# A five-round graph kernel: two dense units a chunk in round 0, and the quotient's intermediates of round 1 in PSUM

**Profiler page.** One profiled execution on the slowest core, in us unless ns is written; L12 is line 12 of the kernel. 1 busy time (PEld: TensorE's weight loads), 2 busy tenths in 40 slices (PEclk: granted clock), 3 DMA queues, 4 the chain that ended last, 5 costly groups with the idle time before them and its releaser, 6 DMA issues.

```text
span 2089.4 us, 27429 instructions
## 1 busy us (share of the span) xinstructions
PE 1222.2 (58%) x6275; PEld 1078.0 (52%) x6275; DVE 1559.8 (75%) x5391; ACT 1384.7 (66%) x4089; POOL 1418.2 (68%) x1391
## 2 busy tenths in 40 slices
PE   2445545454476676777776656666228665656562
PEld 2434545444354554667676645555127654545552
DVE  6878778777588888688887678888627867677674
ACT  1677887877666666578888688888725554545552
POOL 6777777776377777277774676665052777777776
PEclk9877777777555555566756555555566677777776
DMA  3556656564545545388877566665432323323221
GB/s 113 163 188 202 207 168 220 164 219 139 189 140 175 164 161 175 125 266 288 293 256 274 181 234 242 232 236 207 161 99 79 101 91 96 101 86 101 83 64 35
DMA packets 129307, 351.10 MB, mean 168 GB/s; under 512 B 32344, under 2 KB 36279, under 8 KB 129146
## 3 DMA queue, kind: packets, MB, share of 16 engines
q1 hardware_dynamic: 84970, 283.30, 37.8%
q0 software_dynamic: 44176, 66.06, 13.2%
HBM read 167.79 MB, written 182.91 MB: 168 GB/s over the span
## 4 chain that ended last, share of the span: by engine, by line
POOL 35%; ACT 17%; DVE 15%; issue 15%; PE 11%; DMA 6%; SPq 1%; DVEq 0%; POOLq 0%; ACTq 0%
POOL V L629 20%; POOL out_dram L664 10%; POOL XD L629 5%; DVE AG L1422 3%; PE bank L775 3%; PE bank L730 3%; ACT OT L1006 2%; PE bank L723 2%; ACT DY L979 2%; ACT space L1040 2%; ACT space L1132 2%; DVE din_st L1367 2%; DMA XD<-table 2%; ACT DXT L940 1%; ACT OT L1008 1%
## 5 line engine op out<-in xcount | busy, mean ns | idle before, releaser
L629 POOL DMA_INDIRECT V<-table,row_i x784 | 816.8, 1042 | 335.5 <-issue 251.4
L775 PE MATMUL bank<-w1x,DXT 97*128 97x96 f32 x1564 | 330.1, 383 | 160.2 <-ACT DSQ L953 113.0
L775 PEld LDWEIGHTS bank<-w1x,DXT 97*128 97x128 f32 x1564 | 313.0, 296 | 180.1 <-issue 146.6
L723 PE MATMUL bank<-ident,V 128*98 128x128 f32 (+1 forms) x392 | 92.3, 413 | 361.5 <-ACT plain_guess L1023 188.5
L922 ACT ACTIVATE XT<-bank 96x512 f32<-96x512 f32 (+1 forms) x246 | 143.6, 591 | 218.0 <-PE bank L723 217.0
L664 POOL DMA_INDIRECT out_dram<-OT,out_i x197 | 208.9, 1060 | 101.0 <-issue 59.4
L723 PEld LDWEIGHTS bank<-ident,V 128*98 128x98 f32 (+1 forms) x392 | 70.0, 193 | 375.5 <-ACT plain_guess L1023 196.4
L629 POOL DMA_INDIRECT V<-in_x,src_i x196 | 192.6, 983 | 64.8 <-issue 59.1
L629 POOL DMA_INDIRECT XD<-in_x,xd_i x197 | 192.5, 977 | 60.0 <-issue 59.7
L745 PE MATMUL bank<-ident,DX 128*96 128x128 f32 x782 | 189.4, 391 | 0.0
L1422 DVE SCALAR_TENSOR_TENSOR AG<-AG,keep_fwd,space 128x96 f32<-128x96 f32 (+1 forms) x392 | 144.9, 370 | 14.9
(11 more groups left out here) (243 smaller groups left out, 3218.7 us busy)
## 6 DMA issues: line engine op xcount, KB each, us to landing
DX<-in_x SPq DMA_DIRECT2D x39, 960.0 KB, 6.8
out_dram<-DY SPq DMA_DIRECT2D x39, 960.0 KB, 5.5
table<-space SPq DMA_DIRECT2D x96, 384.0 KB, 2.7
table<-OT SPq DMA_DIRECT2D x96, 384.0 KB, 4.5
XD<-table SPq DMA_DIRECT2D x96, 384.0 KB
sums<-AG SPq DMA_DIRECT2D x72, 384.0 KB
sums<-AG SPq DMA_DIRECT2D x24, 768.0 KB
V<-table,row_i POOLq DMA_INDIRECT x784
```

Source lines behind the costliest of these rows:

```text
L629: pool.indirect_dma_start(out=to[:, j, :], out_offset=None, in_=of, in_offset=bass.IndirectOffsetOnAxis(ap=indices[:, at + j:at + j + 1], ...
L723: last = pe.transpose(psT[k % 2][0:rows, j * P:(j + 1) * P], of[:, at + j, :], ident[:, :])
L775: last = pe.matmul(y_bank(k)[:, j * D:(j + 1) * D], DXT[d % 2][:, c * P:(c + 1) * P], w1x[0:D + 1, :], start=True, stop=True)
```

**Timings so far.**

| what | value |
|---|---|
| time, median of 3 runs | 2085.68 us (2085.56 to 2086.7) |
| the profiled execution: its own time, its span | 2091.19 us, 2089.4 us |
| busy share of the span | VectorE 75%, GpSimd 68%, ScalarE 66%, TensorE 58% |
| DMA, mean of the span | 168 GB/s |
| granted TensorE clock, mean | 0.67 |
| chain of work that ended last | GpSimd 35%, ScalarE 17%, VectorE 15%, issue 15%, TensorE 11%, DMA 6% |
| busy in 870 to 1150 us (round 2) | VectorE 234.7, ScalarE 230.3, TensorE 207.0, GpSimd 194.2 us |
| busy in 1800 to 2089 us (round 4) | VectorE 188.3, ScalarE 136.1, TensorE 159.2, GpSimd 217.5 us |
| first gather from a table (round 1) | 549.3 us |

**Task.**

```python
def _L0(x, W, b):    # mean of messages
    out = segment_sum(x[src] @ W + b, dst, N); return out / clip(deg, 1)[:, None]
def _L1(feat, W, b): # softmax over the edges of a destination, per feature
    m = relu(feat[src]) + 1e-7
    a = softmax_by_segment(m, dst); msg = segment_sum(a * m, dst, N)
    return (feat + msg) @ W + b
def _L2(x):          # two hops with self loops, normalised by degree
    h = x
    for _ in range(2): h = segment_sum(norm[:, None] * h[src2], dst2, N)
    return h
def _L3(x, edge_attr, Wq, bq, Wk, bk, We, be, Wv, bv):  # 8 heads of 12
    score = exp(clip((K[src] * Q[dst] / sqrt(12) * E).sum(-1), -5, 5))
    return segment_sum(V[src] * score, dst, N) / (segment_sum(score, dst, N) + 1e-6)
x = layernorm(x + _L0(x)); x = layernorm(x + _L1(x))
x = layernorm(x + _L2(x)); x = layernorm(x + _L3(x, edge_attr))
```

**Change tried.**

- `tick_table` gives two ticks to each chunk of round 0, 84 in place of 86 to round 2, and the rest, 61 in place of 83, to round 3.
- In round 0 TensorE and ScalarE take the first unit of a chunk at other places than the second; TensorE does the products of the first before the turn of the gathered rows.
- Squares of the dense products (DSQ) and HOP3 have three buffers in place of two.
- In round 1 the three intermediate results of the quotient lie in one tile over two PSUM banks, not in SBUF.
- In round 3 ScalarE scales the own rows of chunk n+1 before it waits for the root of chunk n-1, and ScalarE and VectorE do dense ticks before that root.
- In round 4 the gathered rows go to eight buffers (four more in the room of DX, which the dense work has left), the scatter follows seven chunks behind and not three, and M4 lies in DY.

```diff
     table, at = {}, 0
-    plan = [(0, [1] * (NCH - 1) + [0], 5), (1, [0] * NCH, 6), (2, spread(86, NCH - 2) + [0, 0], 6)]
+    plan = [(0, [2] * (NCH - 1) + [0], 5), (1, [0] * NCH, 6), (2, spread(84, NCH - 2) + [0, 0], 6)]
     left = TICKS - at_most(plan) - 6
...
         DY = [sb(f"DY{k}", [P, DC, D]) for k in range(3)]
-        DSQ = [sb(f"DSQ{k}", [P, G, D]) for k in range(2)]
+
+        V4 = V + [t[:, k:k + C, :] for t in DX for k in (0, C)]
+        DSQ = [sb(f"DSQ{k}", [P, G, D]) for k in range(3)]
         DXT = [sb(f"DXT{k}", [D + 1, DC * P]) for k in range(2)]
...
-        space = sb("space", [P, 11072])
+        space = sb("space", [P, 10520])
         place = [0]
...
         MM = [carve(C, D) for k in range(2)]
-        LZ, GZ, U2, U3, SQ1 = (carve(C, D) for _ in range(5))
+        LZ, GZ, SQ1 = (carve(C, D) for _ in range(3))
         MO = [carve(C, D, again=k == 0) for k in range(2)]
-        HOP, HOP3 = ([carve(C, D) for k in range(2)] for _ in range(2))
+        HOP, HOP3 = [carve(C, D) for k in range(2)], [carve(C, D) for k in range(3)]
         SQ3 = carve(C, D)
...
         XB = [carve(C, D) for k in range(2)]
-        M4 = [carve(C, W4) for k in range(2)]
+        M4 = [t[:, :, :].rearrange("p t d -> p (t d)")[:, 0:C * W4].rearrange("p (t d) -> p t d", d=W4) for t in DY[0:2]]
         XA = [carve(C, D) for k in range(2)]
...
-        bank = [ctx.enter_context(nc.psum_tensor(f"bank{i}", [P, 512], F32)) for i in range(8)]
+        bank = [ctx.enter_context(nc.psum_tensor(f"bank{i}", [P, 512], F32)) for i in range(6)]
+        both = ctx.enter_context(nc.psum_tensor("both", [P, 1024], F32))
+        bank += [both[:, 0:512], both[:, 512:1024]]
+
+        UP = both[:, 0:C * D].rearrange("p (t d) -> p t d", d=D)
         psT = [bank[0], bank[1]]
...
-        gv = Ring(sems("gv", 4), {r: real for r in ROUNDS})
+        gv = Ring(sems("gv", 4), {r: real for r in ROUNDS[:4]})
+        g4 = Ring(sems("g4", len(V4)), {4: real})
         gx = Ring(sems("gx", 4), {0: wide_of})
...
                 eng.wait_ge(ring.sem(r, n), ring.value(r, n))
+
+        def dense_stored(eng):
+            for k in range(3):
+                eng.wait_ge(d_stored[k], 16 * len(range(k, ND, 3)))
...
                     sources(n + 1)
+                store_rows(0, n - 2)
                 store_plain24(n - 2)
-                store_rows(0, n - 2)
                 store_plain1(n)
...
                         after(pool, run, r, n - 4)
-                    if r == 4 and has(n - 4):
-                        pool.wait_ge(turned, turns.no[4, n - 4, "v", len(groups(real(n - 4))) - 1] + 1)
-                    gather(V[gv.slot(r, n)], row_i, first_col(r, n), real(n), table[r], gv, r, n)
-                    if r == 4 and n == 3:
-                        for k in range(3):
-                            pool.wait_ge(d_stored[k], 16 * len(range(k, ND, 3)))
-                    if r == 4 and has(n - 3):
-                        scatter(n - 3)
-                if r == 4:
-                    scatter(LAST - 2)
-                ends(r)
-            scatter(LAST - 1)
-            scatter(LAST)
+                    if r < 4:
+                        gather(V[gv.slot(r, n)], row_i, first_col(r, n), real(n), table[r], gv, r, n)
+                        continue
+                    ahead = len(V4)
+                    if n == 4:
+                        pool.wait_ge(d_turned, UNITS)
+                        pool.wait_ge(d_arg, ND)
+                    if has(n - ahead):
+                        pool.wait_ge(turned, turns.no[4, n - ahead, "v", len(groups(real(n - ahead))) - 1] + 1)
+                    gather(V4[g4.slot(4, n)], row_i, first_col(4, n), real(n), table[4], g4, 4, n)
+                    if n == ahead - 1:
+                        dense_stored(pool)
+                    if has(n - ahead + 1):
+                        scatter(n - ahead + 1)
+                if r < 4:
+                    ends(r)
+            for n in range(LAST - len(V4) + 2, LAST - 2):
+                scatter(n)
+            ends(4)
+            for n in range(LAST - 2, NCH):
+                scatter(n)
...
             for n in range(NCH):
-                ticks = list(TICK[0, n])
-                for i in ticks:
+                first, second = TICK[0, n][:1], TICK[0, n][1:]
+                for i in first:
                     dense_std(i)
...
                 look_up(n, 1)
+                for i in first:
+                    dense_times(i)
                 after(pe, x1_root, 0, n)
                 turn(VX[gv.slot(0, n)], 0, n, "x", D + 2)
-                for i in ticks:
+                for i in first:
                     dense_turn(i)
...
                 messages(n)
+                for i in second:
+                    dense_turn(i)
                 look_up(n, 3)
-                for i in ticks:
+                for i in second:
+                    dense_std(i)
                     dense_times(i)
...
                 parts = groups(real(n))
-                landed(pe, gv, 4, n)
-                turn(V[gv.slot(4, n)], 4, n, "v")
+                landed(pe, g4, 4, n)
+                turn(V4[g4.slot(4, n)], 4, n, "v")
                 landed(pe, xe, 4, n)
...
                     act.activation(DY[d % 3][:, at:at + m, :], y, ACT.Copy)
-                    if k > 1:
-                        act.wait_ge(d_red, k - 1)
-                    act.activation(DSQ[k % 2][:, 0:m, :], y, ACT.Square,
+                    if k > 2:
+                        act.wait_ge(d_red, k - 2)
+                    act.activation(DSQ[k % 3][:, 0:m, :], y, ACT.Square,
                                    scale=(1 + EPS / 2) * float(D) ** -0.5).then_inc(d_sq, 1)
...
                         if r in (1, 3):
-                            row = psX[b][j // G][:, j % G * D:(j % G + 1) * D] if r == 1 else HOP3[b][:, j, :]
+                            row = psX[b][j // G][:, j % G * D:(j % G + 1) * D] if r == 1 else HOP3[n % 3][:, j, :]
                             last = act.activation(to, row, ACT.Copy, scale=scale)
...
                 ticks = list(TICK[0, n]) if has(n) else []
-                for i in ticks:
+                first, second = ticks[:1], ticks[1:]
+                for i in first:
                     dense_products(i)
+                    dense_stds(i)
                 normalise(0, n - 2)
...
                     plain_roots(n)
-                    for i in ticks:
-                        dense_stds(i)
+                    for i in first:
                         dense_turned(i)
                     evacuate(0, n, "x", real(n), D + 2)
+                    for i in second:
+                        dense_products(i)
                     plain_rows1(n)
                     evacuate_yz(n)
+                    for i in second:
+                        dense_turned(i)
                     after(act, arg, 0, n - 1)
...
                     dense_roots(i)
+                for i in second:
+                    dense_stds(i)
+                for i in ticks:
                     dense_scaled(i)
...
-            for n in range(NCH + 2):
+            def own_first(n):
                 if has(n):
...
                     me.send(last, scaled, 3, n)
+
+            own_first(0)
+            for n in range(NCH + 2):
+                ticks = list(TICK[3, n]) if has(n) else []
                 normalise(3, n - 2)
...
                     after(act, arg, 3, n - 2)
-                    me.send(act.activation(SQ3[:, 0:w, :], HOP3[1 - n % 2][:, 0:w, :], ACT.Square), squared, 3, n - 1)
+                    me.send(act.activation(SQ3[:, 0:w, :], HOP3[(n - 1) % 3][:, 0:w, :], ACT.Square), squared, 3, n - 1)
+                own_first(n + 1)
+                dense(ticks[:1])
                 row_root(3, n - 1)
-                dense(TICK[3, n] if has(n) else ())
+                dense(ticks[1:])
             dense(TICK[3, "end"])
...
                     after(act, score, 4, n)
+                    if n == 0:
+                        dense_stored(act)
                     after(act, run, 4, n - 2)
...
                     dve.wait_ge(d_sq, k + 1)
-                    me.send(dve.tensor_reduce(d_sum[d % 2][:, at:at + m], DSQ[k % 2][:, 0:m, :], AX, ALU.add), d_red)
+                    me.send(dve.tensor_reduce(d_sum[d % 2][:, at:at + m], DSQ[k % 3][:, 0:m, :], AX, ALU.add), d_red)
                 d = d_begin(i, TIMES_AT + DU + 1)
...
                     me.wait()
-                    then(dve.tensor_tensor(U3[:, 0:w, :], AG[1][b][:, 0:w, D:2 * D], GZ[:, 0:w, :], ALU.mult))
-                    then(dve.scalar_tensor_tensor(out=U2[:, 0:w, :], in0=U3[:, 0:w, :], scalar=-2.0,
-                                                  in1=GZ[:, 0:w, :], op0=ALU.add, op1=ALU.mult))
-                    then(dve.tensor_tensor(U3[:, 0:w, :], AG[1][b][:, 0:w, 0:D], U2[:, 0:w, :], ALU.mult))
-                    me.send(dve.tensor_tensor(AM[b][:, 0:w, :], XD[xd.slot(1, n)][:, 0:w, :], U3[:, 0:w, :], ALU.subtract), am, 1, n)
```

(14 more changed lines are left out.)

**Forecast.** The prediction summed by stage, each bounded by its engines' work or loop: 2085.7 + 47 (round 0) + 3 (round 1) - 64 (rounds 2 and 3) - 38 (round 4) = about 2034 us, 8 times in 10 between 1998 and 2066.

**Effect.** Run time went up by 5.5%.

The changed kernel takes 2200.65 us (median of 4 runs, 2197.43 to 2206.86) against 2086.19 us (4 runs): 1.0549 of the time before, 95% interval 1.0523 to 1.0575, or about 114 us more. The forecast was 2034 us.

What follows compares the result with a forecast made beforehand.

Steps and rivals of the forecast that it cites:

- the own rows scaled before they are wanted: Round 3: this, fewer units and dense work before the root wait cut a chunk from 14.1 to 11.7 us, -60 us.
- 1.9 us more a chunk for a second unit: Round 0: a second dense unit a chunk raises it to 22.4 us, over 25 chunks +47 us.
- The rival that the prediction named: Round 0 takes added operations in series, +125 us; round 3 gives 20, round 4 38; about 2156 us; slower: 0.06.
- 0.06: Whole kernel: the chance given to its being slower by over 0.2%.
- nothing else there limits: Round 4: 32 more gathers of 1.25 us fill GpSimd's 40.3 us gap with no other limit, -38 us.
- The prediction's own rows: Round 1: a 384-wide VectorE operation took 557 ns with a PSUM operand, 549 without; three a chunk, +3 us.
- Round 2: Round 2 loses two dense units; with round 3's -60 us the two rounds together give -64 us.

**Why the prediction was wrong.**

The prediction summed engine time by stage and found 2034 us. The kernel took 2200.65, mainly because of waits that come from the place of an instruction in its queue: one in the DMA queue in round 3, two in round 0. None of them shows in any engine's busy time.

**The main cause, in round 3 (about 103 us).** The step that failed: with 22 units fewer, "the own rows scaled before they are wanted" and dense work before the wait for the root, a chunk would need 11.7 us and the round would lose 60. It took the earlier scaling as a gain without a price, from ScalarE's side alone. The rows it scales (XE) are loaded by a DMA that stands in the DMA queue behind two stores, of the running sums and of the normalised rows; so the load is issued only when VectorE and ScalarE have made those, and with the change ScalarE wants the loaded rows right then. It stood 137.2 us in the round for them, 7.7 before, and the round went from 362.7 to 407.3 us. With nothing moved but this load, ahead of both stores in the queue, the round took 304.0 us and the kernel 2099.87 instead of 2200.65. A second run says the same from the other side: with the change kept but the units dealt out as before, round 3 took 465.9 us against 362.7, 103 us more for the same dense work. The forecast gain for the round was 60 us, and with the load early it is 58.7 (362.7 - 304.0), so the size of the term came out near. How much of it the fewer units give and how much the order, no run shows. The Trainium skill ("DMA: Bandwidth & Descriptors", section "Anatomy of one DMA — SWDGE (gpsimd) path") says that DMA engines do not wait on semaphores themselves, and that such a wait is spent on the issuing sequencer before dispatch; the section is on DMAs that GpSimd issues, and this queue is SyncE's. The traces agree in what they show: the queue passes the store of sums at 1445.80 us, just after VectorE's running sum (1445.7), the store of rows at 1446.25 and the load at 1447.24, and the load, which needs neither, runs no earlier.

**The second cause, in round 0 (61 us of 99).** The prediction estimated 1.9 us more a chunk for a second unit, about the 2.1 us of work that it adds to ScalarE, +47 in all. The round lost 98.9. The step that failed is of the same kind: work was added up by engine, and the order in TensorE's and VectorE's queues was not followed. The second unit's turn (a transpose on TensorE) waits for ScalarE to empty a bank, and the last look-up of the chunk, four matmuls that were ready to go, was put behind it; VectorE waits for the look-up, and ScalarE for VectorE. With the look-up put ahead of that turn alone, round 0 ended at 602.8 us and not at 648.2, and the kernel took 2158.95 us. VectorE's dense work, which stood ahead of the shift that ScalarE needs, cost another 16 us: with it moved behind as well, round 0 ended at 586.8. What remains, 40 us over the 546.4 us of one unit a chunk, is near the forecast 47; that it is the added engine time in a loop from engine to engine is argued, not shown. The rival that the prediction named took each added operation in series, at 5 us a chunk, and 4.1 were measured (98.9 / 24); but 1.9 of these were one place in a queue, and for round 3 the rival too had a gain, of 20 us, where 44.6 were lost. A slower kernel deserved far more than 0.06.

**Which weighs how much.** With the three orders mended and all else of the change kept, the kernel took 2042.89 us, 9 above the forecast. By the traces the three places make 61.4 us in round 0 (648.2 - 586.8) and 106.0 in round 3 (407.3 - 301.3), together 167 us, as much as the 167 us by which the forecast missed. That the mended kernel comes so near is in part luck: round 0 then costs 37.5 us where 47 were forecast, and round 4 gives 27.4 where 38 were, and the two errors nearly cancel.

**Round 4** was forecast at -38 us and gave -29.4. The mechanism was right: with eight chunks of gathers ahead, the 40.3 us that GpSimd stood for the first normalised rows are gone. What failed is that "nothing else there limits": at the end of the round, where the gathers are done, GpSimd stood 7.8 us for rows that ScalarE had not made yet and 8.0 us for the last store of sums, before the last three chunks can be scattered. GpSimd is still what fills the round: 395.9 us busy, 118.5 us of issue between its DMAs and these 15.8 us, of 539.8. No run took the change of round 4 alone.

**Round 1** was forecast at +3 us and measured +1.6. The prediction's own rows, 8 ns more for a 384-wide operation, give about 1 us for three operations of twice that width in 25 chunks, and the measured durations only 0.4: an operation of 768 columns whose result goes to PSUM took 968 ns and 958 in SBUF. The Trainium skill ("VectorE: DVE Perf Modes", section "The TRN2 errata — SBUF-src ops pay a fixed extra latency per instruction") gives an instruction with a PSUM source 120 fixed cycles and one from SBUF 58, that is 65 ns more at 0.96 GHz; an estimate by that page would be 3 x 65 ns x 25 chunks = 4.9 us. The traces do not show such a step for these f32 operations with one operand in each memory: 953 to 966 ns with a PSUM source, 957 to 959 without, and the measurement decides. **Round 2** was forecast to give 4 us with two units fewer and gave none.

**What to carry to other kernels.**

When work is moved earlier or added in one engine's order, list for each thing it needs who issues it and what stands ahead of that in the issuer's queue; a load that was issued a whole chunk early can become one that is issued just when it is wanted, with its full latency in every turn. An instruction that waits for another engine should stand behind all that is ready and wanted elsewhere, most of all where the loop goes from engine to engine. And where a loop is already about as long as the stage allows, a share of idle time is no room: here ScalarE and VectorE were busy under 80% of round 0, and a second unit with some 2.1 us of work on each still cost 1.7 us a chunk in the better order.

**What the runs showed of the hardware.**

- A load of 384 KB from the table took 5.0 to 6.2 us from its issue in three chunks of round 3 that the chain shows (5.28 us at 1447.24), where stores of the same size took a median of 3.2 us in that round and 3.6 over the whole run; nearly all of it was exposed once the issue was late.
- For VectorE a PSUM operand or result made next to no difference at 768 f32 columns: 953 to 968 ns against 957 to 959.
- In round 4 one issue of the DMA queue held it for up to 17 us (17.13 us at 2013.65), before the change too (17.07 us at 1823.49).
